# First attention of an eight-stage Flamingo kernel: constants and weight loads moved into the block that loads the input, values' zeroing moved from GpSimd to VectorE, the wait for the transposed context moved to the stage's end

## The diff under test

`load_inputs` is no longer called ahead of the stages; `l0_attention` calls it, with its own loads, a function that makes its constants, the columns to be zeroed and a semaphore for them. SP now issues x and gates, then the six weights, `ctx_n` (on a semaphore of its own, `s_cn`), the mask, and only then the four pieces of `ctx_t`. GpSimd makes the stage's constants behind the identities in this first block, without the zeroing; before its last two memsets it waits for the zeroing (`s_v0`). VectorE does the zeroing as its first instruction. In the attention block GpSimd has nothing left; the heads of TensorE and VectorE wait for one count of `s_c` less; ScalarE waits for `s_cn` instead of all the context, and for the transposed context at the end of its loop.

```diff
-def load_inputs(chip):
+def load_inputs(chip, loads, constants, zeroed, s_zero):
...
                 sp.dma_start(chip.gates[:, 4:8], a["g_ffn"].partition_broadcast(P)).then_inc(chip.s_in, 16)
-                sp.dma_start(chip.ctx_n[:, :, :], a["ctx"].rearrange("b p n -> p b n")).then_inc(chip.s_ctx, 16)
+                for dst, src, landed in loads:
+                    sp.dma_start(dst, src).then_inc(landed, 16)
                 for k in range(KT):
                     sp.dma_start(chip.ctx_t[:, k, :].rearrange("p (b t) -> p b t", b=NB),
...
                                             pattern=[[-1, P]], channel_multiplier=1).then_inc(chip.s_const, 1)
+                constants(pool)
...
             @block.vector
             def _(dve):
+                nc.vector.memset(zeroed, 0.0).then_inc(s_zero, 1)
                 dve.wait_ge(chip.s_const, 4)
                 dve.wait_ge(chip.s_in, 16 * 3)
...
-        layernorm_all(chip, "a0", transposed=False, loads=[
+
+        def constants(pool):
+            nc.gpsimd.memset(ones16[:], 1.0).then_inc(s_c, 1)
+            nc.gpsimd.memset(sel8[:], 1.0).then_inc(s_c, 1)
+            nc.gpsimd.memset(grp[:], 1.0).then_inc(s_c, 1)
+            nc.gpsimd.memset(nmax[:], 0.0).then_inc(s_c, 1)
+            pool.wait_ge(s_c, 4)
...
+            pool.wait_ge(s_c, 10)
+            pool.wait_ge(s_v0, 1)
+            for s in range(2):
+                nc.gpsimd.memset(vsteps[:, s, :, 64:72], 1.0).then_inc(s_v1, 1)
+
+        load_inputs(chip, [
             (wqk[:, :, :], a["l0_wqk"], s_w), (bqk[:, :], a["l0_bqk"], s_w), (wv[:, :], a["l0_wv_t"], s_w),
             (wo[:, :], a["l0_wo_t"], s_w), (bvb[:, :], a["l0_bv"].partition_broadcast(P), s_w),
             (bo[:, :], a["l0_bo"].rearrange("(p a) -> p a", a=1), s_w),
-            (mask[:, :, :], a["mask"].rearrange("b a n -> (a b) n").partition_broadcast(P), s_w)])
+            (chip.ctx_n[:, :, :], a["ctx"].rearrange("b p n -> p b n"), s_cn),
+            (mask[:, :, :], a["mask"].rearrange("b a n -> (a b) n").partition_broadcast(P), s_w)],
+            constants, chip.regA[:, 0:2 * WN * VB], s_v0)
+        layernorm_all(chip, "a0", transposed=False)
...
-                @block.gpsimd
-                def _(pool):
-
-                    nc.gpsimd.memset(ones16[:], 1.0).then_inc(s_c, 1)
-                    nc.gpsimd.memset(sel8[:], 1.0).then_inc(s_c, 1)
-                    nc.gpsimd.memset(grp[:], 1.0).then_inc(s_c, 1)
-                    nc.gpsimd.memset(nmax[:], 0.0).then_inc(s_c, 1)
-                    nc.gpsimd.memset(chip.regA[:, 0:2 * WN * VB], 0.0).then_inc(s_c, 1)
...
-                    for s in range(2):
-                        nc.gpsimd.memset(vsteps[:, s, :, 64:72], 1.0).then_inc(s_v1, 1)
...
                     pe.wait_ge(s_w, 16 * 7)
-                    pe.wait_ge(s_c, 11)
+                    pe.wait_ge(s_c, 10)
                     pe.wait_ge(s_v1, 2)
...
                     act.wait_ge(s_w, 16 * 7)
-                    act.wait_ge(chip.s_ctx, 16 * (1 + KT))
+                    act.wait_ge(s_cn, 16)
...
                     step(NB - 1, last=True)
+                    act.wait_ge(chip.s_ctx, 16 * KT)
...
-                    dve.wait_ge(s_c, 11)
+                    dve.wait_ge(s_c, 10)
...
         chip = Chip(nc, ctx, args, out)
-        load_inputs(chip)
         for stage in SUBLAYERS:
```

More of the change, by code:

```diff
@@ L308, in l0_attention @@
         s_c = sem("consts_ready")
+        s_v0 = sem("zeros_of_v_ready")
         s_v1 = sem("ones_of_v_ready")
+        s_cn = sem("context_rows_landed")
         s_proj = sem("proj_ready")
@@ L331, in l0_attention @@
         s_x = sem("x_updated")
-        layernorm_all(chip, "a0", transposed=False, loads=[
+        def constants(pool):
[4 more added lines that the diff above has]
+            pool.wait_ge(s_c, 4)
+            for q in range(4):
+                if q:
+                    pool.wait_ge(s_c, 4 + q)
+                nc.gpsimd.affine_select(out=sel8[32 * q:32 * q + 32], in_=sel8[32 * q:32 * q + 32],
+                                        compare_op=ALU.is_equal, fill=0.0, base=0,
+                                        pattern=[[-1, 8], [0, P]], channel_multiplier=1).then_inc(s_c, 1)
+            pool.wait_ge(s_c, 8)
+            nc.gpsimd.affine_select(out=grp[:], in_=grp[:], compare_op=ALU.is_ge, fill=0.0, base=0,
+                                    pattern=[[-8, 16], [0, 8]], channel_multiplier=1).then_inc(s_c, 1)
+            pool.wait_ge(s_c, 9)
+            nc.gpsimd.affine_select(out=grp[:], in_=grp[:], compare_op=ALU.is_ge, fill=0.0, base=7,
+                                    pattern=[[8, 16], [0, 8]], channel_multiplier=-1).then_inc(s_c, 1)
+            pool.wait_ge(s_c, 10)
[3 more added lines that the diff above has]
+        load_inputs(chip, [
             (wqk[:, :, :], a["l0_wqk"], s_w), (bqk[:, :], a["l0_bqk"], s_w), (wv[:, :], a["l0_wv_t"], s_w),
@@ L552, in _ @@
                     nc.vector.tensor_reduce(lo4, gv, AX.X, ALU.add).then_inc(s_c, 1)
-                    dve.wait_ge(s_c, 12)
+                    dve.wait_ge(s_c, 11)
                     nc.vector.scalar_tensor_tensor(out=neg_lo[:, 0:1], in0=lo4[:, 2:3], scalar=-1.0, in1=lo4[:, 3:4],
@@ L557, in _ @@
                                                    op0=ALU.mult, op1=ALU.subtract).then_inc(s_c, 1)
-                    dve.wait_ge(s_c, 14)
+                    dve.wait_ge(s_c, 13)
                     def second(b):
```

## What the kernel has to compute

```python
x = x + tanh(g_xattn[0]) * L0_xattn(layernorm(x), ctx, mask, Wq, bq, Wk, bk, Wv, bv, Wo, bo)
x = x + tanh(g_ffn[0]) * L0_ffn(layernorm(x), w1, w2, w3)
# ... three more pairs, L1 to L3

def L0_xattn(qk, v, masks, ...):     # 512 columns are cut into 4 patches of W = 128; H = 8 heads of dh = 8
    q, k = Wq @ qp + bq, Wk @ qp + bk           # from the normalised x
    val = Wv @ vp + bv                          # from the context
    scores = where(masks > 0, q.T @ k / sqrt(dh), -1e9)
    o = gelu(softmax(scores) @ val)
    return (Wo @ o + bo) * masks
```

## The kernel as it stood

| what | value |
|---|---|
| median of three runs | 1702.91 us (1700.91 to 1710.1) |
| the profiled execution | 1697.46 us |
| its span, first to last instruction | 1695.7 us |
| TensorE busy in the span | 1434.3 us (85%) |
| VectorE | 1014.6 us (60%) |
| ScalarE | 356.0 us (21%) |
| GpSimd | 69.9 us (4%) |
| DMA over the span | 44.56 MB, mean 26 GB/s |

### Its profile

The page is one execution under the profiler, slowest core; times in us unless marked ns, Lnnn a source line. Parts: engine busy times, 40 slices in busy tenths (PEclk is TensorE's granted clock), DMA queues, the critical chain, the costliest instruction groups (busy, mean ns, idle before and its releaser), DMA issues. The chain is left out here.

```text
span 1695.7 us, 26587 instructions
## 1 busy us (share of the span) xinstructions
PE 1434.3 (85%) x8867; PEld 887.1 (52%) x8875; DVE 1014.6 (60%) x1651; ACT 356.0 (21%) x705; POOL 69.9 (4%) x101
## 2 busy tenths in 40 slices
PE   0799957999999986798899999999687789996565
PEld 0566723444444435565677776667443656652232
DVE  2677657787783117333476676666534256767886
ACT  0333322111113003100211212211111223322221
POOL 4000001000000000000000000000004000000000
PEclk9899966999999997899999999999888799997887
DMA  5000000110100008100000000000220000000000
GB/s 207 1 1 0 1 23 33 38 38 19 37 14 1 0 15 182 71 0 0 18 27 22 26 26 20 26 20 18 79 35 1 1 1 1 0 0 1 12 19 19
DMA packets 52312, 44.56 MB, mean 26 GB/s; under 512 B 38498, under 2 KB 38690, under 8 KB 51363
## 3 DMA queue, kind: packets, MB, share of 16 engines
q1 hardware_dynamic: 52258, 43.85, 8.7%
HBM read 41.74 MB, written 2.10 MB: 26 GB/s over the span
## 5 line engine op out<-in xcount | busy, mean ns | idle before, releaser
L924 DVE TENSOR_SCALAR f_side<-f_chunk 128x1536 f16<-128x1536 f32 x165 | 148.2, 955 | 45.4 <-PE f_sum L768 44.1
L768 PE MATMUL f_sum<-f_side,f_diag 128*128 128x512 f16 x495 | 122.4, 390 | 8.1 <-DVE f_side L924 6.7
L768 PEld LDWEIGHTS f_sum<-f_side,f_diag 128*128 128x128 f16 x495 | 48.1, 100 | 90.4 <-issue 44.7
L1565 PE MATMUL a_ps_b<-h_all,weights_a 128*128 (+1 forms) x768 | 90.5, 276 | 1.2 <-PEq L124 1.2
L1565 PEld LDWEIGHTS a_ps_b<-h_all,weights_a 128*128 128x128 f32 x768 | 87.5, 192 | 5.9 <-issue 5.9
L1653 PE MATMUL a_ps_y<-weights_a,a_o_t 128*128 128x512 f32 x192 | 87.0, 599 | 2.8 <-DVE a_v_ones L1785 2.0
L787 PE MATMUL f_gate<-h_all,f_w_t 128*128 128x512 f32 (+1 forms) x176 | 86.7, 593 | 0.0
L787 PE MATMUL f_up<-h_all,f_w_t 128*128 128x512 f32 (+1 forms) x176 | 79.6, 592 | 0.0
L839 PE MATMUL f_sum<-weights_a 128*128 128x512 f32 (+1 forms) x176 | 75.7, 592 | 0.0
L446 PE MATMUL a_o<-weights_a 128*128 128x128 f32 x512 | 71.3, 291 | 0.0
L382 PE MATMUL a_proj<-h_all,a_wqk 128*128 (+1 forms) x64 | 36.0, 675 | 40.8 <-PEq L375 39.5
(11 more groups left out here) (334 smaller groups left out, 2664.8 us busy)
## 6 DMA issues: line engine op xcount, KB each, us to landing
f_chunk<-in_l_w SPq DMA_DIRECT2D x30, 256.0 KB, 3.1
weights_a<-in_l_wgu SPq DMA_DIRECT2D x16, 232.0 KB
weights_a<-in_l_wq SPq DMA_DIRECT2D x48, 64.0 KB, 2.4
weights_a<-in_l_wo SPq DMA_DIRECT2D x1, 3072.0 KB, 11.8
weights_a<-in_l_wd SPq DMA_DIRECT2D x16, 192.0 KB, 3.1
x_res<-in_x SPq DMA_DIRECT2D x1, 2048.0 KB, 8.2
ctx_nat<-in_ctx SPq DMA_DIRECT2D x1, 2048.0 KB, 13.5
ctx_tr<-in_ctx_tr SPq DMA_DIRECT2D x4, 512.0 KB, 13.6
```

Source lines behind the costliest of these rows:

```text
L768: mm = nc.tensor.matmul(psum[:, j, :], diag[:, k, :], side[:, k % RING, j * D:(j + 1) * D], start=(k == 0), stop=(k == LEVELS - 1), skip_g ...
L924: nc.vector.tensor_scalar(side[:, k % RING, :], wch[:, u, :], bounds[k], steps[k][0], ALU.is_le if k < ZERO else ALU.is_gt, ALU.mult).then ...
L1565: mm = nc.tensor.matmul(pb[:, u % 2, g * P:(g + 1) * P], wq_of(k, u, g), h_t[:, k, bass.ds(b * P, P)], start=(k == 0), stop=(k == KT - 1))
```

## On the chip

Change in run time: -0.87%.

The changed kernel takes 1687.44 us in the median of seven runs (1685.11 to 1696.24), the kernel before 1703.71 (1700.91 to 1710.1, seven runs): 16.3 us less. The ratio of the runs is 0.9913, interval 0.9893 to 0.9933. The forecast was 1688.0. The profiled execution takes 1687.38 us, its span 1685.6.

The account below looks back on a forecast made before the run. GpSimd's serial constants and zeroing were taken to hold TensorE's start: 39.47 - 24.60 = 14.9 us saved, from a profiled 1697.46 to 1682.6; with the median 5.45 us above the profiled execution, 1688.0 us, range 1680 to 1696.

Parts of the forecast that it names:

- What bounded the start: Between layer norm and first attention: GpSimd alone works, 23.86 to 38.73 us, holding TensorE's first matmul until 39.47.
- The zeroing: First block, VectorE: 9.3 us taken for 8704 columns, ending at 10.1 (8.2 to 11.1), before the statistics at 11.07.
- The mask: Load queue: lands at 21.9 us, or 23.6 with dips, instead of 27.1, before the attention opens at 23.86.
- the dips: DMA shares of 0.32 and 0.70 beside small transfers; coming once more, they land the mask 1.7 us later, at 23.6.
- The bound: First block, SP: at 1.07 us each, twelve issues from 2.41 end at 15.3, before the block's end at 15.92.
- ScalarE's moved wait: Attention: the wait for the transposed context, landing about 27 us, moves to the loop's end and passes at once.
- the opening of the attention's block: Kept at 23.86 us as the layer norm is untouched; plus 0.74 us, TensorE starts at 24.60.
- The rest moves forward as one piece: Everything after TensorE's start: nothing depends on absolute time, so the profiled execution falls from 1697.46 to 1682.6 us.
- Blocking: First block: GpSimd's constants stand still while VectorE zeroes, ending at 18.2; only 12.6 us saved, 1690.3 us; chance 0.06.
- Transfers shared: Load queue: transfers not served in order, x and gates land near 25 to 27 us; about 1703 us; chance 0.05.
- SP held up: First block: the queue takes no more issues until transfers drain, 10 of 14.9 us lost; 1698 us; chance 0.04.
- The clock: Attention loop: TensorE's low clock stays after the shifted start; 49 us cost if through half the loop, 1737; chance 0.03.

Follow-up runs that it names:

- the repeat: The changed kernel run once more with no edit; median 1691.56 us of six runs, 0.9919 of the kernel before.
- experiment 3: Changed kernel with GpSimd's 12 constants put back into the attention's block, zeroing still on VectorE in the first; 1697.38 us, 0.9963 of before.
- experiment 8: Changed kernel with x loaded in eight pieces, zeroing and later tanh on ScalarE, the mask on its own count; 1685.49 us, 0.9868 of before.
- experiments 2 and 4: Changed kernel: in 2, seven weight loads back in the layer norm's block, 1691.07 us; in 4, ScalarE's transposed-context wait back at the head, span 1684.4 us.

## Afterwards

### Why the prediction was right

**What bounded the start.** Right. GpSimd's serial work stood between the layer norm and TensorE; with it gone TensorE starts 1.07 us behind the normalising, where 1.02 was reckoned.

**The terms.** The zeroing was to end at 10.1 us and ended at 10.01; that is 9.2 us from SP's first issue, where 9.3 was taken. Its cover of 1 us was 0.5, since the gates came earlier. The constants were to end near 9.2 apart from the last two; they ended at 8.60. The mask was to land at 21.9 to 23.6 and landed at 22.2, so taking the transposed context's 2.1 MB at the queue's 400 GB/s off its landing was sound. The 1.7 us allowed for the dips do not follow from their rows (shares of 0.32 and 0.70 lack 0.68 + 0.30 = 1.0); the mask was ahead of the opening by either. SP was to finish at 11.1, at most 15.3, and finished at 11.92. The bound held by its sum alone: its 1.07 us per issue was not the slowest pace but the mean of four, the first of which took 2.54, and the mask's issue took 3.20. ScalarE's moved wait was costed at nothing, and is: the context lands at about 27 us, and at the head it would have cost half a microsecond of the start.

**What was mis-sized.** I kept the opening of the attention's block at 23.86; it came 0.6 us earlier, as the statistics began at 10.51 in place of 11.07. That is the gates' landing, which the repeats show to vary by 0.6 us without the change. Hence 15.4 us at the start where 14.9 was predicted, and TensorE at 24.09 where 24.60 was, with 24.75 in the repeat.

**The step that failed for the profiled execution.** "The rest moves forward as one piece" gave 1682.6 us for it; it took 1687.38. The later stages aren't one fixed piece: the third attention alone has two lengths 10 us apart, and the profile of before had the short one. The forecast of the median came out because it was made against the median, not the profile. That it came within 0.6 us is luck: the gain forecast, 14.9, was 16.3 in the first medians and 14.4 in the repeat, whose median was 1691.56, and the median of before rose by 0.8 from three runs to seven.

**The rivals.** Blocking: excluded, 4.55 us against 4.54; VectorE's zeroing, too, ends at 10.00 us in experiment 3, where GpSimd does nothing beside it. Transfers shared: excluded, x landed at 8.9 us though the weights and the natural context, 2.4 MB, had been issued behind it by 6.45. SP held up: not in this kernel, where the statistics end 3.4 us after SP; in experiment 8, where they end earlier, it is what holds the block. The clock: not in the changed kernel, whose first attention takes 211 us in both executions, as before; but what the rival describes, a low level kept into the loop after a shifted start, is there in experiments 2 and 4, at a price of 7 us and not of 49. And in the third attention the same two levels make single executions differ by more than half of the gain.

### What to carry to other kernels

Work that depends on no input, and the loads of a stage, belong into the earliest stretch in which their engine waits anyway; what moving them is worth is read at the first instruction that waited for them, and undoing the parts one at a time (0.6 to 1.3, 2.9 to 3.5 and 6.8 to 7.4 us here, against the two executions of the changed kernel) tells which of them did it. They need not add up to the whole 15: the zeroing was put back beside the load, not into the attention, where it had cost its full 7.35. An engine's last issue or operation holds a block's end for all engines, so what is moved in must end before the one that sets that end. Where executions of one kernel differ by more than the effect, compare the time of that first instruction, and medians of many runs, not the spans of two profiles.

### What the runs showed of the hardware that was not expected

A VectorE memset's record is shorter than its work: 8704 float32 columns are recorded as 7.31 us but take 9.2, and four of 2176 are recorded as 1.87 each at a spacing of 2.28. The idle time that the timeline shows ahead of such a memset is its own. GpSimd's memset of the same columns is 7.35 us with no such gap, so the equal records of the two engines hide a difference of a quarter.

A single issue on SP can take seven times its usual time: the mask's took 3.20 us where others of this kernel take 0.42 to 0.79, and began while x was still moving; before, the first piece of the transposed context took 2.54 of the 4.28 us that four took the earlier trace rows. None of it showed in TensorE's start. It is not the mask's own: in experiment 8, where the block's end did hang on SP, the mask's issue took 0.58, and x's eight pieces 3.73 in place of 0.46 for x whole.
